# Shared-key attention: VectorE's residual with its row statistics placed behind the first half's normalisation

## The chip, the cores and the metric

The kernel runs on 1 core of one Trainium2 chip. The metric is device time in microseconds (us). TensorE (PE) multiplies and transposes into PSUM, VectorE (DVE) and ScalarE (ACT) read PSUM, GpSimd (POOL) works in SBUF alone, SyncE (SP) issues the transfers.

## The reference, cut to what matters

The program is two gated cross-attention layers with feed-forward layers, on 32 batches of 256 rows by 256 columns. Both cross-attention blocks share one key and one value among 16 heads of width 16:

```
x = x + tanh(g) * attention(layernorm(x), ctx)     # per batch
attention: q = h @ Wq ; k, v = src @ Wk, src @ Wv  # k, v: 256 x 16, shared by the heads
           out = softmax(q_head @ k.T) @ v ; out @ Wo
```

In layer 0 the keys come from every row of the context (stage A). In layer 1 each query first picks its nearest context row by a largest score, and keys and values come from the picked rows (stage C). Stage B, a quantised feed-forward layer, lies between them; a causal attention (D) and a mixture of four experts (E) follow.

## The kernel before, in words

Stages A and C are one function, `mqa`, called with kind "A" or "C". Each engine runs its own program; semaphores join them. A loop goes over the batches, and every engine has a written order of items for one step, in the strings `PAIR_PE`, `PAIR_ACT` and `PAIR_DVE` (lines 35 to 46). A step i works on several batches at once: prep items `p0` to `p5` for batch i+2 (transpose of the normalised rows, query, key and value products, in C the nearest row as well), scores of batch i+1 whose row maxima DVE takes (`s0` to `s15`), the transposed scores and exponentials of batch i (`x`, `t0` to `t15`), and the closing items of batch i and i-1. A name with a minus belongs to batch i-1.

The closing items of a batch are these. `v0`, `v1-`: the exponentials times the values on PE, copied out by ACT. `T0`, `T1-`: PE transposes that copy back (line 899), and DVE divides it by the softmax sums (`half`: reciprocal at line 702, two products at line 707). `OT-`: transposition of the whole result. `PR-`: the output product on PE (line 911), and on DVE, in `post`, the residual: one scalar_tensor_tensor of 128x512 which reads the product from PSUM and updates the rows of `x_all` (line 718), then a wait for that instruction itself, then two bn_stats that give the row statistics of the next layer norm (line 721).

`NM0`, `NM1-`: the row maxima reach the transposed scores. When DVE has taken `s0` to `s7` (or `s8` to `s15`), POOL splits the negated maxima into three bf16 parts (lines 511 to 518), PE transposes them (line 918), ACT copies them (line 620), and a matmul adds them to the transposed scores (line 863). PE's `x0` to `x7` each hold, for two slots, the transposed scores (line 855), the plain scores for the row maxima (line 840), and that addition. There are 16 slots, and plain and transposed scores each rotate through three PSUM banks. A plain score therefore waits for the maximum taken two slots before; the first ones of a step wait for `s14` and `s15` of the step before.

All other items of PE (`p`, `v`, `T`, `OT-`, `PR-`, `NM`) go through two work banks in turn, in the order of `PAIR_PE`. An item can start on PE when the reader of the item two places before has freed the bank. PE's order around the end of a step is:

```
A:  ... x6 PR- x7 T0 | x0 NM1- v1- x1 p0 ...
C:  ... x6 v0 NM0 PR- x7 T0 | x0 p0 NM1- x1 ...
```

So the next item on the bank of `PR-` is the next step's `NM1-` in A and its `p0` in C; the bank of `T0` goes to `v1-` in A and to `NM1-` in C. The reader of `PR-` is line 718, the reader of `T0` is line 707. The item `NM1` in DVE's order issues nothing. `post` is called with the step i and works on batch i-1; the statistics are read only when the stage is over.

Of the kernel before, what the change touches and what calls it, by code (L numbers as in the profile page):

```python
# [27 lines left out]
def sl(i, n):  # L28
# [12 lines left out]
    "C": "t0 t1 p0 NM1- t2 t3 p1 t4 t5 t6 t7 v1- t8 t9 p4 p3 t10 t11 p5 OT- t12 t13 v0 NM0 t14 t15",  # L41
}
PAIR_DVE = {
    "A": "s0 s1 s2 s3 s4 s5 T1- s6 s7 NM0 s8 s9 N p2 s10 s11 s12 s13 PR- s14 s15 NM1 T0",
    "C": "s0 s1 s2 s3 s4 s5 p2 s6 s7 NM0 s8 s9 T1- s10 s11 p5 N s12 s13 PR- s14 s15 NM1 T0",
}


# [2492 lines left out]
```

## Time and profile before

| What | us |
|---|---|
| median of 3 runs (4288.26 to 4291.33) | 4288.39 |
| profiled execution | 4295.33 |
| its span, first to last instruction | 4293.5 |
| PE busy in the span | 3882.2 (90%) |
| DVE busy | 2342.1 (55%) |
| ACT busy | 1992.5 (46%) |
| POOL busy | 1007.8 (23%) |

Stage A takes roughly 40 to 820 us of the span and stage C 1240 to 2165 us. Matmuls overlap in the records, so a busy PE is not a PE at its peak. The granted clock of TensorE over the whole span is 0.940 of full speed.

### The profile page before, as it was taken

The numbers are of one execution on the slowest core, as the hardware profiler recorded it, in microseconds if no ns is written. First come the engines' busy times: TensorE is split into PE (matmuls) and PEld (weight loads), VectorE is DVE, ScalarE is ACT, GpSimd is POOL, SyncE is SP. The second block draws the span as 40 slices with busy tenths as digits, with TensorE's granted clock in tenths as the row PEclk, the third lists the DMA queues.
The fourth block names the chain that finished last, engine by engine and source line by source line (L and its number), as shares of the span: only waits on it lengthen the run. The fifth ranks groups of instructions, "written<-read, shape, count | busy, mean of one in ns | idle before, by whom it ended". The sixth has DMA issues, their size and how long they took to land. (4 is left out here: it accounts for less than half of the span.)

```text
span 4293.5 us, 80917 instructions
## 1 busy us (share of the span) xinstructions
PE 3882.2 (90%) x25940; PEld 2738.1 (64%) x25962; DVE 2342.1 (55%) x5373; ACT 1992.5 (46%) x3548; POOL 1007.8 (23%) x2672
## 2 busy tenths in 40 slices
PE   5999999656669999999979999999899999999999
PEld 3555555344456655556546666666688888888888
DVE  5555555589956666666546666666533333333333
ACT  2555555488835555555535555555423223232232
POOL 2333333100012222222235555555200000000000
PEclk9999999888868999999879999999899999999999
DMA  4222222100011111111100000000201000000000
GB/s 138 69 67 65 69 64 72 39 1 0 0 39 54 58 56 58 55 59 59 42 10 21 20 20 20 20 20 25 91 15 30 15 29 15 15 29 15 29 15 15
DMA packets 150008, 164.20 MB, mean 38 GB/s; under 512 B 18192, under 2 KB 139024, under 8 KB 149904
## 3 DMA queue, kind: packets, MB, share of 16 engines
q1 hardware_dynamic: 149904, 162.85, 11.9%
q8 instruction: 61, 1.00, 0.1%
q14 instruction: 43, 0.35, 0.0%
HBM read 104.06 MB, written 58.72 MB: 38 GB/s over the span
## 5 line engine op out<-in xcount | busy, mean ns | idle before, releaser
L693 DVE TENSOR_REDUCE a_neg_max<-psum 128x2 f32<-128x512 f32 x512 | 329.3, 686 | 236.6 <-PE psum L840 234.1
L693 DVE TENSOR_REDUCE c_neg_max<-psum 128x2 f32<-128x512 f32 x512 | 327.8, 684 | 138.4 <-PE psum L840 135.9
L591 ACT ACTIVATE c_exps<-psum 128x512 f32<-128x512 f32 x512 | 278.0, 595 | 250.8 <-PE psum L863 250.7
L1376 DVE TENSOR_REDUCE d_neg_max<-psum 128x2 f32<-128x256 f32 (+1 forms) x512 | 261.2, 552 | 201.7 <-PE psum L1515 199.5
L591 ACT ACTIVATE a_exps<-psum 128x512 f32<-128x512 f32 x512 | 278.0, 595 | 140.9 <-PE psum L863 140.4
L1277 ACT ACTIVATE d_exps<-psum 128x512 f32<-128x512 f32 (+1 forms) x512 | 223.4, 488 | 227.2 <-PE psum L1542 225.6
L2467 PE MATMUL psum<-e_hidden_l,e_e_l_high 128*128 128x512 f32 x1024 | 320.9, 394 | 0.0
L2408 DVE SCALAR_TENSOR_TENSOR e_y<-psum,wts,e_y 128x192 f32<-128x192 f32 x256 | 107.0, 418 | 246.6 <-PE psum L2486 246.6
L2467 PEld LDWEIGHTS psum<-e_hidden_l,e_e_l_high 128*128 128x128 f32 x1024 | 192.9, 188 | 45.1
L450 POOL TENSOR_TENSOR c_pool_dump<-c_pool_hold 128x1 f32<-128x1 f32 x288 | 56.0, 194 | 648.6 <-PE psum L882 297.7
L1515 PE MATMUL psum<-d_k_by_parity,d_q_high_low 32*128 32x256 f32 (+1 forms) x1536 | 207.8, 374 | 0.0
L1539 PE MATMUL psum<-d_q_by_parity,d_k_stationary 32*128 32x512 f32 (+1 forms) x1536 | 205.2, 370 | 0.0
L2467 PE MATMUL psum<-e_hidden_l,e_e_l_low 128*128 128x512 f32 x512 | 202.0, 394 | 0.0
L2373 DVE CAST e_hidden_l<-e_hidden_f 128x512 fp32r<-128x512 f32 x160 | 70.9, 443 | 235.8 <-ACT e_hidden_f L2271 235.8
L2271 ACT ACTIVATE e_hidden_f<-psum 128x512 f32<-128x512 f32 x160 | 94.6, 599 | 223.4 <-PE psum L2467 223.2
L2486 PE MATMUL psum<-e_out_weights,e_hidden_e_up 128*128 128x192 f32 x1024 | 169.1, 326 | 0.0
L2486 PEld LDWEIGHTS psum<-e_out_weights,e_hidden_e_up 128*128 128x128 f32 x1024 | 166.1, 190 | 0.0
L450 POOL TENSOR_TENSOR a_pool_dump<-a_pool_hold 128x1 f32<-128x1 f32 x288 | 56.4, 196 | 459.1 <-ACT a_q L571 181.1
L2467 PE MATMUL psum<-e_xt,e_e_w_high 128*128 128x512 f32 x512 | 160.5, 394 | 0.0
L882 PE MATMUL psum<-a_exps,a_v_ones 128*32 128x512 f32 x1024 | 158.5, 748 | 0.6 <-issue 0.6
L855 PE MATMUL psum<-c_q_stacked,c_k_stationary 48*128 48x512 f32 x512 | 152.0, 538 | 3.1 <-ACT c_exps L591 1.8
L855 PE MATMUL psum<-a_q_stacked,a_k_stationary 48*128 48x512 f32 x512 | 149.0, 510 | 4.3 <-ACT a_exps L591 3.0
(385 smaller groups left out, 9358.5 us busy)
## 6 DMA issues: line engine op xcount, KB each, us to landing
a_q_stacked<-q_high_low SPq DMA_DIRECT2D x384, 64.0 KB, 2.3
c_q_stacked<-q_high_low SPq DMA_DIRECT2D x384, 64.0 KB, 2.3
q_high_low<-a_q_high_low SPq DMA_DIRECT2D x32, 512.0 KB, 2.7
q_high_low<-c_q_high_low SPq DMA_DIRECT2D x32, 512.0 KB, 2.7
x_all<-in_x_dram SPq DMA_DIRECT2D x4, 2048.0 KB, 16.0
a_ctx<-in_ctx_t_dram SPq DMA_DIRECT2D x32, 256.0 KB, 2.8
c_ctx<-in_ctx_t_dram SPq DMA_DIRECT2D x32, 256.0 KB, 2.8
x_rows<-d_x SPq DMA_DIRECT2D x32, 256.0 KB, 2.2
```

Of the source, the lines that this page charges most:

```text
L450: g.tensor_tensor(POOL_DUMP[:, k:k + 1], POOL_HOLD[:], POOL_HOLD[:], ALU.add)
L591: s_.activation(EX[:, exp_slot(t)], st_bank[bank(n, t)], ACT.Exp).then_inc(exp_done, 1)
L693: v.tensor_reduce(NM[:, h % 2, :, 2 * e + h // 2, m], sc_bank[bank(n, u)].rearrange("p (t k) -> p t k", t=2), AX.X, ALU.max, negate=True). ...
L855: mm(st_bank[bank(n, u)], KB[rows, n, c * P:(c + 1) * P], QST[rows, n, 4 * m + 2 * h:4 * m + 2 * h + 2].rearrange("p h q -> p (h q)"), sta ...
L882: i = mm(w_bank[f][32 * r:32 * r + 32, :], VP[:, n, k, :], EX[:, 8 * half + 4 * k + r, :], start=k == 0, stop=k == 1)
L1277: s_.activation(EX[:, 4 * m + r, cols], st_bank[bank(n, t)][:, 0:256 if k else 512], ACT.Exp).then_inc(exp_done, 1)
L1376: v.tensor_reduce(NM[:, :, t, r, m], sc_bank[bank(n, u)][:, 0:512 if t else 256].rearrange("p (e k) -> p e k", e=2), AX.X, ALU.max, negate ...
L1515: i = mm(out, QS[rows, n, x, m, t * P:(t + 1) * P], KE[rows, y, m, :, 0:keys], start=False, stop=k == 2, skip_group_check=True)
L1539: mm(out, KT[rows, x, m, c * P:(c + 1) * P], QE[rows, y, m, :, first:S], start=False, stop=False, skip_group_check=True)
L2408: v.scalar_tensor_tensor(Y[:, t, M0:D], ob[m % 2], self.WTS[:, sl(4 * g + t, 1), e], Y[:, t, M0:D], ALU.mult, ALU.add).then_inc(o_used, 1)
L2467: i = mm(ring[at % RING], WT[name][x][:, cc, b * P:(b + 1) * P], rhs, start=cc == 0 and k == 0, stop=cc == chunks[name] - 1 and k == 2)
L2486: i = mm(ob[m % 2], PLAIN[src][:, cc, t * P:(t + 1) * P], WO[name][:, cc], start=cc == 0, stop=cc == 3)
```

## The change

DVE's item `PR-` goes from between `s13` and `s14` to the end of the step, behind `T0`. The orders of PE, ACT, POOL and SP are as before, and no instruction is added or removed.

```
 PAIR_DVE = {
-    "A": "s0 s1 s2 s3 s4 s5 T1- s6 s7 NM0 s8 s9 N p2 s10 s11 s12 s13 PR- s14 s15 NM1 T0",
-    "C": "s0 s1 s2 s3 s4 s5 p2 s6 s7 NM0 s8 s9 T1- s10 s11 p5 N s12 s13 PR- s14 s15 NM1 T0",
+    "A": "s0 s1 s2 s3 s4 s5 T1- s6 s7 NM0 s8 s9 N p2 s10 s11 s12 s13 s14 s15 NM1 T0 PR-",
+    "C": "s0 s1 s2 s3 s4 s5 p2 s6 s7 NM0 s8 s9 T1- s10 s11 p5 N s12 s13 s14 s15 NM1 T0 PR-",
 }
```

## Rows read from the trace of the kernel before

**Rows 1.** Busy time by stretch: stages A, C, D, two steps of A, two low-clock stretches.

```profile
core 0: us, PE busy (x) PEld busy (x) DVE busy (x) ACT busy (x) POOL busy (x), PEclk, DMA share, GB/s
112.00:787.20 675.20, 627.77 (x4270) 374.52 (x4271) 397.67 (x808) 380.34 (x721) 246.03 (x716) 0.94 0.21 66
1315.62:2080.22 764.60, 719.17 (x4730) 457.31 (x4729) 465.94 (x1094) 393.90 (x732) 207.58 (x677) 0.94 0.18 58
2260.00:3040.00 780.00, 772.62 (x7987) 493.54 (x7985) 482.25 (x1102) 431.43 (x926) 433.53 (x977) 1.00 0.06 21
226.90:250.63 23.73, 22.13 (x150) 12.98 (x150) 13.72 (x28) 13.17 (x25) 8.63 (x25) 0.93 0.20 66
345.47:367.50 22.03, 20.39 (x150) 12.76 (x150) 13.82 (x29) 13.16 (x25) 8.70 (x25) 1.00 0.22 71
255.65:259.05 3.40, 3.40 (x16) 0.48 (x15) 0.06 (x1) 0.60 (x1) 0.19 (x1) 0.50 0.22 67
1702.90:1706.30 3.40, 3.40 (x15) 2.38 (x13) 1.30 (x3) 1.91 (x4) 0.09 (x1) 0.50 0.26 75
```

**Rows 2.** PE's waits in stage A, 112 to 787 us: total, times, longest.

```profile
PE psum L918 <- POOL a_neg_max_parts L518: 36.7, 29, 1.5
PE psum L840 <- DVE a_neg_max L693: 7.9, 28, 0.4
```

**Rows 3.** PE's waits in stage C, 1315 to 2080 us.

```profile
PE psum L918 <- POOL c_neg_max_parts L518: 17.8, 28, 1.0
PE psum L840 <- DVE c_neg_max L693: 7.7, 26, 0.4
```

**Rows 4.** Timeline of DVE, end of a step of A: start, length, instruction, idle before.

```profile
250.63 0.75 DVE L718 SCALAR_TENSOR_TENSOR x_all<-psum,tanh_gates,x_all 128x512 f32 x1 [0.99 <-PE psum L911]
251.53 0.75 DVE L721 BATCH_NORM_STATS2 row_stats<-x_all  x2
252.20 1.27 DVE L693 TENSOR_REDUCE a_neg_max<-psum 128x2 f32<-128x512 f32 x2
253.39 0.25 DVE L702 RECIPROCAL a_rec<-psum 128x16 f32<-128x16 f32 x1
253.76 0.49 DVE L707 TENSOR_TENSOR a_o<-psum,a_rec 128x128 f32<-128x128 f32 x2
```

**Rows 5.** Timeline of PE at the same place of stage A.

```profile
250.75 0.40 PE L840 MATMUL psum<-a_k_moving,a_q_stacked 48*128 48x256 f32 x4
251.32 0.66 PE L899 MATMUL psum<-ident_f,a_o_raw 128*128 128x128 f32 x4
253.18 0.49 PE L863 MATMUL psum<-a_neg_max_t,max_row_select 64*128 64x512 bf16 x2
255.22 0.40 PE L918 MATMUL psum<-ident_b,a_neg_max_parts 128*128 128x128 bf16 x4 [1.54 <-POOL a_neg_max_parts L518]
255.54 3.59 PE L882 MATMUL psum<-a_exps,a_v_ones 128*32 128x512 f32 x16
```

**Rows 6.** Timeline of PE, the same products four steps later.

```profile
350.37 1.92 PE L882 MATMUL psum<-a_exps,a_v_ones 128*32 128x512 f32 x16
```

**Rows 7.** Timeline of POOL at the place of rows 4: first and last of six.

```profile
253.55 0.20 POOL L450 TENSOR_TENSOR a_pool_dump<-a_pool_hold 128x1 f32<-128x1 f32 x1 [5.09 <-DVE a_neg_max L693]
254.80 0.27 POOL L518 TENSOR_TENSOR a_neg_max_parts<-a_neg_max_rest,a_neg_max_parts 128x16 bf16<-128x16 f32 x1
```

**Rows 8.** Timeline of PE, end of a step of C.

```profile
1725.47 0.40 PE L840 MATMUL psum<-c_k_moving,c_q_stacked 48*128 48x256 f32 x4
1727.90 0.49 PE L863 MATMUL psum<-c_neg_max_t,max_row_select 64*128 64x512 bf16 x2
1728.32 0.66 PE L775 MATMUL psum<-ident_f,c_xn 128*128 128x128 f32 x4
1729.93 0.39 PE L918 MATMUL psum<-ident_b,c_neg_max_parts 128*128 128x128 bf16 x4 [0.95 <-POOL c_neg_max_parts L518]
1730.26 0.80 PE L855 MATMUL psum<-c_q_stacked,c_k_stationary 48*128 48x512 f32 x2
1730.85 0.63 PE L840 MATMUL psum<-c_k_moving,c_q_stacked 48*128 48x256 f32 x4
```

**Rows 9.** Timeline of DVE at the same place of stage C.

```profile
1726.93 1.27 DVE L693 TENSOR_REDUCE c_neg_max<-psum 128x2 f32<-128x512 f32 x2
1729.13 1.29 DVE L693 TENSOR_REDUCE c_neg_max<-psum 128x2 f32<-128x512 f32 x2 [0.15 <-POOL c_neg_max_rest L513]
```

## The prediction, made before the changed kernel was run

> **What bounds the kernel now.** I read the page for shares, then busy time by stretch, then PE's waits by stage, then the timelines of one step's end. PE is the bound: in A and C it is busy 93% and 94% of the stretch, the others at most 61% [rows 1]. So only what PE waits for, and the clock it runs at, count. In A its waits are for POOL's split maxima (36.7 us in 29 waits) and for DVE's maxima (7.9 in 28) [rows 2]; in C the same two, 17.8 and 7.7 [rows 3]. All sit at the end of a step. The reader should see the reason in rows 4: DVE stands idle 0.99 us for the output product, runs the residual and its statistics from 250.63 to 252.20, and only then takes the maxima `s14` and `s15`, although their scores had left PE at 251.15 [rows 5]. POOL starts at 253.55, ends at 255.07 [rows 7], and PE starts the transposition at 255.22 after 1.54 us idle [rows 5].
>
> The second thing to see is the clock. The stages A and C show 0.94 granted, stage D 1.00 [rows 1]. The low stretches come right behind this idle time: 255.65 to 259.05 is at 0.50 (1.2 GHz instead of 2.4), and the `v1-` products in it take 3.59 us [rows 5] against 1.92 us in a step without a fall [rows 6]. A step with a fall lasts 23.73 us, one without 22.03 [rows 1], so a fall costs 1.70 us. Over A the loss is 0.06 x 675.2 = 40.5 us, about 24 falls in 29 steps; over C 0.06 x 764.6 = 45.9 us, about 27 falls in 28 [rows 1]. In D, where PE is busy 99%, there are none.
>
> **The change, part by part.** No instruction is added, none removed, nothing on PE, ACT, POOL or SP moves, so no transfer is passed. Three DVE instructions (0.75 and twice 0.41 us) move past `s14`, `s15` and `T0`'s three.
>
> *Removed: the wait and the block ahead of `s14`.* In A, `s14` starts at about 251.20, when its scores are there, instead of 252.20: 1.00 us earlier, and `s15` ends at 252.47 instead of 253.47. POOL's chain of 1.6 us (253.47 to 255.07) then ends at 254.07, and 0.15 later, as now, PE could start `NM1-`: 254.22.
>
> *Added: a bank freed late.* `NM1-` in A also needs the bank of `PR-`, now freed behind `T0`. `T0`'s scores of PSUM are ready at 251.98 [rows 5], so DVE goes on without a wait: reciprocal 252.39, products 252.76 to 253.25, residual 253.25 to 254.05 (a gap of up to 0.05 and its 0.75 [rows 4]), bank free for PE at 254.1 to 254.2. That is the same moment as POOL's, so neither hides a gain of the other. `NM1-` starts at 254.2 against 255.22: 1.0 us per step. Queued behind it on PE is everything (`v1-`, `x1`); `v1-` needs the bank of `T0`, free at 253.25. On DVE the statistics now stand ahead of the next `s0`, which ends at about 255.55 instead of 255.1; `x1` needs it after `v1-`, at about 256.8, so this is covered by 1.2 us; without `v1-` between it would cost. Bounds for this term: 0 if the residual is released only when it was (a bank free at 255.1), 1.28 us, the mean wait of rows 2 (36.7/29), if all goes. I take 1.0, as the rows of the step give it. 30 steps have both the residual and the maxima: 30 us.
>
> In C the bank of `PR-` goes to `p0`, which now starts at 1728.32 behind `x0` [rows 8]. New times, counted from the scores at 1725.87 in the same way: `s14` 1725.92 (1726.93 now [rows 9]), `s15` to 1727.19, `T0` 1727.1 to 1727.97, residual to 1728.75 or 1728.87, `p0` 1728.9, 0.55 us *later* than now. POOL is ready at 1728.8, so `NM1-` follows `p0` at once (0.45 behind its start), at 1729.3 against 1729.93, and `x1` at 1729.65 against 1730.26. But `x1`'s second plain score needs `s0`, and `s0` comes behind the statistics, not at 1729.13 as now [rows 9]: it ends at 1728.8 + 0.15 + 0.35 + 0.33 + 0.68 = 1730.3. At full clock that score would now start at 1730.26 + 0.34 + 0.11 = 1730.7, so the step gains about 0.35 us. In the steps of the other parity `x0` waits for `s14` and `s15` now (the 26 waits of line 840 [rows 3]); there `p0` keeps its moment, since `x0` moves up by 1 us and the bank doesn't, and the rest is the same sum: 0.35. Bounds: -0.2 (the bank another 0.55 late) and 0.94, the mean of rows 3 ((17.8 + 7.7)/27). With 30 steps: 10 us.
>
> *The clock.* PE's idle in front of `NM1-` in A falls from 1.54 to about 0.5 us. What is left between the last score product and `v1-` is the end of `x0` (253.67) to 254.5 instead of 255.54. The nearest rows are the step of 22.03 us, whose idle was the same as its neighbours', and stage D without falls at 1% idle. So falls need such a gap, and a smaller gap gives fewer, but no row says how many. Bounds: 0 and all (40.5 and 45.9 us). In A two thirds of the idle time go: I take 85% of the falls, 34 us. In C one idle time of 0.9 us in front of `p0` takes the place of 0.95 in front of `NM1-`, but from `x7` to `x1` it is 0.6 us less: I take 60%, 28 us.
>
> The Trainium skill (TensorE: Matmul & The Clock Gate, section Part 1: The HAM clock gate) advises to model the ramp penalty as less than 1% of a kernel's span and not to fit to it. By that rule the clock would hold under 43 us in all and the sum could lose no more there; the rows show 86 us, 2.0% of the span, so I let the rows decide.
>
> Sum: 30 + 10 + 34 + 28 = 102 us off 4295.33 (span 4293.5 and 1.8 around it) gives 4193 for an execution like the profiled one. That one lies 6.9 us over the median, so the forecast is 4186 on the scale of the median. Stages B, D, E keep their work. B's clock varies too, which can shift by a few us either way.
>
> **The rivals.**
>
> *The gaps shrink and the clock falls as before (0.18).* The 40 us of waits go, the 86 of the clock stay: 4288 - 40 = 4248. For it: in C a new idle time in front of `p0` of nearly the same length, and transpositions instead of products on both sides. Against it: the gap is shorter in both stages. The Trainium skill (same page, section A second HAM failure mode: psum-queue depth-cycling) tells of a kernel whose clock goes up and down because PE idles briefly and often between groups of matmuls while it changes PSUM banks. That would be this case, and D's rows speak against it.
>
> *The wait only changes its name (0.07).* In A the residual's bank is as late as POOL's parts are now: it needs 1 us more than I count between `T0`'s products and the release. In C `p0` then loses 1.5 us where `NM1-` has 0.95 to give. About 4280 to 4292, within 0.2%. Against it: DVE's chain holds only instructions with known lengths in rows 4.
>
> *Slower: `x1` waits for the row maxima in C (0.05).* The residual's block of 1.57 us (250.63 to 252.20) used to fill DVE's idle time ahead of `s14`, and now stands between `T0` and `s0`. `s0` starts at 1729.13 now; if it starts over 0.9 us later than that instead of my 0.5, `x1`'s scores come later than they do, and the idle time moves behind `x1` begun, where the clock stays low. Each 0.5 us past that point costs 15 us over 30 steps, and with all falls kept and A's gain halved by late maxima it gives 4300. Against it: the 3 DVE instructions are 1.6 us, of which 1.0 is won back ahead of `s14`.
>
> **How the numbers follow.** Forecast 0.70, the others as given. Within the forecast the least is all waits and falls gone: 4288.4 - 40 - 86 = 4162; the most is a third of the falls gone, 4288 - 40 - 29 = 4220. The range reaches over the first rival to 4255 and leaves out the other two and a sliver at each end. A measurement of this kernel tells about 0.2% (8.6 us) from no change. Faster by more holds forecast and first rival and a little of the second: 0.90; within it 0.06; slower 0.04.
>
> **What would show each step.** In A: `s14` at 0.05 us behind the last score product, PE's wait at line 918 down from 1.54 to about 0.5 us with either POOL or line 718 as releaser, steps of 21.0 us where the clock doesn't fall. In C: an idle time of 0.6 to 0.9 us in front of line 775 released by line 718, none in front of line 918, steps of about 27.0 us with a fall (764.6/28 = 27.3 now [rows 1], less 0.35) and 25.3 without. Granted clock of A 0.98 to 1.00, of C 0.97 or more. I am wrong if the clock of A and C stays at 0.94 (first rival), if line 918 still waits 1.5 us (second), or if line 840 in `x1` waits for DVE by more than 0.5 us (third).

## The result and the profile after

The changed kernel takes 4178.91 us (median of 4 runs, 4175.73 to 4179.55) against 4288.33 us before. The ratio is 0.9742, 95% interval 0.9726 to 0.9759: 109 us faster, where 102 us and 4186 us were forecast. The profiled execution took 4179.52 us, its span is 4177.7 us, the granted clock over it 0.960 against 0.940.

Busy time by stretch of the kernel after, with columns as in [rows 1]: stage A, stage C, stage D, two successive steps of A, two successive steps of C.

```profile
core 0: us, PE busy (x) PEld busy (x) DVE busy (x) ACT busy (x) POOL busy (x), PEclk, DMA share, GB/s
111.94:727.28 615.34, 589.82 (x4270) 367.68 (x4269) 397.90 (x809) 380.62 (x722) 246.28 (x717) 0.99 0.23 72
1304.67:1992.93 688.26, 651.40 (x4536) 417.62 (x4535) 445.87 (x1052) 378.48 (x702) 198.07 (x649) 1.00 0.19 62
2160.00:2920.00 760.00, 754.48 (x7794) 482.20 (x7792) 470.37 (x1073) 421.49 (x905) 422.27 (x951) 1.00 0.06 21
305.14:326.25 21.11, 19.98 (x147) 12.57 (x146) 13.74 (x29) 13.18 (x25) 8.72 (x26) 1.00 0.23 75
326.25:347.31 21.06, 20.51 (x154) 13.01 (x151) 13.83 (x29) 13.13 (x25) 8.64 (x26) 1.00 0.23 75
1687.31:1712.91 25.60, 24.48 (x174) 15.76 (x173) 16.57 (x40) 13.95 (x26) 7.38 (x25) 1.00 0.20 62
1712.91:1738.31 25.40, 23.89 (x167) 15.26 (x166) 16.56 (x41) 14.06 (x26) 7.31 (x25) 1.00 0.20 62
```

The reader should see three things against [rows 1]. First, the same 4270 matmuls of A take 615.34 us instead of 675.20, and C's steps 25.5 us instead of 27.3. Second, the granted clock went from 0.94 to 0.99 in A and to 1.00 in C: the falls behind the end of a step are nearly gone. Third, a step of A without a fall went from 22.03 to 21.06 and 21.11 us, so the shorter wait is there as well.

PE's waits of the kernel after, in total, times, longest. The first line is from 27 steps of A (133.08 to 708.85 us), the three others are from 26 steps of C (1304.67 to 1967.65):

```profile
PE psum L918 <- POOL a_neg_max_parts L518: 21.2, 27, 1.0
...
PE psum L775 <- DVE x_all L718: 14.4, 26, 0.8
PE psum L911 <- ACT c_o_raw L600: 13.4, 26, 0.6
PE psum L840 <- DVE c_neg_max L693: 2.2, 12, 0.2
```

In A the wait in front of `NM1-` is 0.79 us on average (21.2/27) where it was 1.27 [rows 2], and the wait for DVE's maxima at line 840 has left the list. Two kinds of step alternate in A. Before, `NM1-` waited 1.54 us in one kind, and 1.02 us in the other, where `x0` had also waited for line 840; after, it waits 0.55 and 1.03 us, and `x0` waits in neither. In C the wait for POOL at line 918 [rows 3] is gone, and a new one stands where the prediction put it: line 775, which is `p0`, waits for line 718, the residual that frees its bank.

The timeline of DVE and of PE at the end of a step of C, kernel after:

```profile
1736.33 1.29 DVE L693 TENSOR_REDUCE c_neg_max<-psum 128x2 f32<-128x512 f32 x2 [3.74 <-PE psum L840]
1738.31 0.74 DVE L718 SCALAR_TENSOR_TENSOR x_all<-psum,tanh_gates,x_all 128x512 f32 x1
1739.20 0.75 DVE L721 BATCH_NORM_STATS2 row_stats<-x_all  x2
1739.97 2.49 DVE L693 TENSOR_REDUCE c_neg_max<-psum 128x2 f32<-128x512 f32 x4
...
1739.11 0.66 PE L775 MATMUL psum<-ident_f,c_xn 128*128 128x128 f32 x4 [0.29 <-DVE x_all L718]
1739.60 0.39 PE L918 MATMUL psum<-ident_b,c_neg_max_parts 128*128 128x128 bf16 x4
1739.92 0.50 PE L855 MATMUL psum<-c_q_stacked,c_k_stationary 48*128 48x512 f32 x2
1740.25 0.28 PE L840 MATMUL psum<-c_k_moving,c_q_stacked 48*128 48x256 f32 x1
1740.72 0.50 PE L840 MATMUL psum<-c_k_moving,c_q_stacked 48*128 48x256 f32 x3 [0.19 <-DVE c_neg_max L693]
1740.94 0.51 PE L863 MATMUL psum<-c_neg_max_t,max_row_select 64*128 64x512 bf16 x2
1741.38 1.99 PE L801 MATMUL psum<-c_xnt,c_wq 128*128 128x256 f32 x8
```

The residual ends at 1739.05 and `p0` starts 0.06 us later. `s0` runs from 1739.97 to 1740.65, and the second plain score of `x1` starts at 1740.72, behind it. From `x1`'s first matmul to the next item (line 801) it is 1.46 us here, and 1.28 in the steps of the other kind.

### The profile page after: what moved, and what is told of

The parts are those of the page before. It is cut to its first block and busy times, and to the rows that moved or that the text cites. A ratio compares the mean times of both kernels' runs of the same rounds, so it can differ in the third digit from the quotient of the medians.

```text
span 4177.7 us, 80939 instructions
## 1 busy us (share of the span) xinstructions
PE 3795.5 (91%) x25962; PEld 2699.5 (65%) x25962; DVE 2340.3 (56%) x5373; ACT 1994.3 (48%) x3548; POOL 1008.1 (24%) x2672
## 5 line engine op out<-in xcount | busy, mean ns | idle before, releaser
L1144 POOL TENSOR_TENSOR d_pool_dump<-d_pool_hold 128x1 f32<-128x1 f32 x320 | 62.1, 194 | 367.1 <-PE psum L1542 141.2
L840 PE MATMUL psum<-c_k_moving,c_q_stacked 48*128 48x256 f32 x1024 | 140.9, 306 | 8.1 <-DVE c_neg_max L693 5.8
```

The costliest lines, as they stand in the source:

```text
L840: i = mm(sc_bank[bank(n, u)][:, t * S:(t + 1) * S], QST[rows, n, 4 * m + h, t * P:(t + 1) * P], KA[rows, n], start=True, stop=True, skip_g ...
```

## The experiments

Two theories stood against each other. **Two terms:** the change shortens PE's wait (some 40 us by the sum), and, since the clock falls behind this idle time, the shorter wait also removes falls at 1.7 us each. **Waits alone:** only the length of the waits counts, and the clock falls for another reason. The ratios are each to the kernel before on the same chip.

**1. The wait filled, not shortened.** On the kernel before, PE runs products whose result the transpositions overwrite, before it waits for POOL. This is fill_a; fill_c has `kind in "C"` and four products, fill_ac both.

```
                         m = int(x[2])
-                        pe.wait_ge(nm_step, 8 * at(s, 1 - m)[0] + 4 * m + 4)
                         f = use(s, x)
+                        if m == 1 and kind in "A":
+                            for _ in range(8):
+                                mm(w_bank[f][:, 0:2 * P], self.IDB[:], self.SEL2[:].rearrange("p k c -> p (k c)"), start=True, stop=True)
+                        pe.wait_ge(nm_step, 8 * at(s, 1 - m)[0] + 4 * m + 4)
```

> The kernel before, with PE's wait in front of NM1- in stage A filled: eight products of 128x256 in bf16, whose result the transpositions overwrite. The waits stay as they are. Theory (the change gained about 40 us by shorter waits and the rest by TensorE's clock, which falls behind this idle time): the falls of stage A go, steps last 22.0 us instead of 23.7, some 40 us off, about 4248 us. Rival (only the length of the waits counts, and the clock falls for another reason): no gain, 4288 us, or up to 10 us slower where the products outlast the wait.

> The kernel before, with four products of 128x256 in bf16 on PE ahead of its wait for the split maxima in front of NM1-, in stage C alone. All waits stay. Theory (in C the clock is most of the gain, 46 of 56 us): falls go from most steps, which then last 25.7 us instead of 27.3: 30 to 45 us off, ratio 0.990 to 0.993. Rival (C's falls went because products moved together, not because PE was busier): no gain, ratio 1.000, or a few us slower as the four products outlast the short wait of every second step.

> The kernel before with both fillings: eight products in A, four in C, ahead of the wait in front of NM1-. No order is changed and every wait stays. Theory (the two stages' clocks are apart): the sum of both single fillings, ratio 0.976. Rival (the gains overlap, as one stage's end sets the other's start): ratio 0.981 or above.

Measured: fill_a 4245.39 us, ratio 0.9881 (0.9865 to 0.9898); fill_c 4243.68 us, 0.9881 (0.9864 to 0.9897); fill_ac 4204.34 us, 0.9793 (0.9777 to 0.9810). The kernel before, 27 steps of A and 26 steps of C:

```profile
133.90:766.36 632.46, 589.18 (x3998) 352.27 (x3996) 371.12 (x754) 355.61 (x675) 233.98 (x675) 0.94 0.21 68
1370.20:2080.22 710.02, 667.10 (x4370) 424.80 (x4369) 432.51 (x1014) 363.75 (x676) 190.74 (x624) 0.94 0.18 58
```

fill_a, the same steps of A and of C:

```profile
130.85:725.72 594.87, 579.64 (x4214) 365.10 (x4212) 370.94 (x754) 355.62 (x675) 233.54 (x675) 1.00 0.22 72
1323.38:2026.09 702.71, 661.97 (x4370) 420.84 (x4369) 432.12 (x1014) 363.67 (x676) 190.08 (x624) 0.95 0.18 58
```

fill_c, the same steps:

```profile
134.28:763.27 628.99, 587.75 (x3998) 352.13 (x3996) 371.07 (x754) 355.47 (x675) 233.69 (x675) 0.94 0.21 68
1362.79:2030.06 667.27, 637.87 (x4474) 406.57 (x4473) 432.29 (x1014) 363.68 (x676) 190.07 (x624) 1.00 0.19 61
```

In fill_a PE does 216 matmuls more in A (4214 against 3998) and the stretch is 37.6 us shorter: steps of 22.0 us, granted clock 1.00. In fill_c it does 104 more in C, and the stretch is 42.7 us shorter. DVE and POOL are busy for the same time.

The edit has a second part, which the expectations left out: PE's wait for its bank (in `use`) now stands ahead of its wait for POOL, in both stages, so also in the stage that gets no products. PE's wait in C, the kernel before and fill_a (its line 921 is line 918 before):

```profile
PE psum L918 <- POOL c_neg_max_parts L518: 16.8, 26, 1.0
...
PE psum L921 <- POOL c_neg_max_parts L518: 14.6, 26, 1.0
```

From the end of POOL's last instruction to the transposition it is 0.13 us before and 0.06 in fill_a. With 0.08 us less wait per step, C of fill_a has 22 falls in 26 steps instead of 26 and takes 702.71 instead of 710.02 us. In A of fill_c the wait is 32.0 instead of 34.0 us, one fall is missing, and the stretch is 3.5 us shorter. So the stage without products is the fair comparison for what the products do: 34.1 us in A (628.99 to 594.87) and 35.4 in C (702.71 to 667.27), by added work alone. The falls are thus caused by PE's idle time at the end of the step, and each is a real cost; waits alone is refuted.

The order of the two waits also fits the misses of the expectations. fill_a gained 51 us and not 41, of which 7.3 are in C; fill_c gained 51 where 30 to 45 were expected, with no fall left in 26 steps and 3.5 us from A. fill_ac was expected at the sum of the two, 0.976, which lies outside its interval: the sum counts these 10.8 us twice, and without them it is 0.9787, inside.

**2. The wait put back by steps.** On the changed kernel, POOL's chain in front of `NM1-` of stage A gets n more one-column additions, n = 4 and 8:

```
                     pool.wait_ge(nm_step, done + 2)
                     hold(10 + m)
+                    for k in range(8 if m == 1 and kind == "A" else 0):
+                        hold(12 + k)
```

> The changed kernel with four more one-column additions on POOL in the chain of the split maxima of the second half in stage A, about 0.13 us each, so that NM1- starts some 0.5 us later. Theory: 30 x 0.5 = 16 us for the wait, and some of the lost falls of the clock come back, 5 to 15 of them at 1.7 us: 4203 to 4220 us. Rival (waits alone): 4195 us and still about 4 falls in A.

> As the kernel with four, but eight additions: NM1- in stage A some 1.05 us later, nearly where it stood before the change. Theory: 32 us for the wait and about 20 falls more at 1.7 us: about 4245 us, granted clock of A back at 0.94 to 0.95. Rival (waits alone): 4211 us with the clock of A at 0.98 or 0.99.

Measured: delay4 4216.79 us, ratio 0.9809 (0.9792 to 0.9825), and delay8 4249.54 us, 0.9894 (0.9877 to 0.9910). Against the 0.9742 of the change that is 29 and 65 us given back. The same 27 steps of A, kernel with four, then with eight additions, and the wait of each (lines 920 and 520 there are 918 and 518 before):

```profile
141.54:755.71 614.17, 575.54 (x3996) 350.84 (x3995) 371.14 (x756) 355.70 (x675) 248.54 (x784) 0.95 0.21 69
...
PE psum L920 <- POOL a_neg_max_parts L520: 37.1, 27, 1.6
```

```profile
140.20:784.55 644.35, 590.27 (x3997) 353.52 (x3995) 371.11 (x756) 355.40 (x675) 265.17 (x892) 0.93 0.20 66
...
PE psum L920 <- POOL a_neg_max_parts L520: 52.5, 27, 2.2
```

The falls of the granted clock in the first 29 steps of A, counted in each trace, against the mean wait in front of `NM1-` (with that for `s14` and `s15` in the kernel before):

| Kernel | mean wait, us | falls in 29 steps | us per step |
|---|---|---|---|
| change | 0.79 | 4 | 21.32 |
| change, 4 additions | 1.37 | 19 | 22.75 |
| before | 1.55 (34.0 + 7.9 in 27) | 24 | 23.42 |
| change, 8 additions | 1.94 | 29 | 23.86 |

The wait of four additions is 0.58 us longer and would cost 16 us in 27 steps; the stretch is 38 us longer than that of the change, and these steps have 14 falls more. With eight it is 31 us of wait and 69 of time. So the step costs 2.2 to 2.4 times what the wait does. The run with eight came at 65 us, where 66 had been expected (4245 against 4179).

**3. One stage at a time.** The change in the order of A alone, and of C alone.

```
PAIR_DVE = {
-    "A": "... s12 s13 PR- s14 s15 NM1 T0",
+    "A": "... s12 s13 s14 s15 NM1 T0 PR-",
     "C": "... s12 s13 PR- s14 s15 NM1 T0",
```

> The change in stage A's order alone. Theory (the two stages gain apart, A by 1 us of wait per step and by some 20 falls of the clock fewer): about 60 us off, ratio 0.986, stage C as before with a fall in every step. Rival (the loss of one stage's falls depends on when the other starts): well off 60 us.

> The change in stage C's order alone. Theory: steps of C 25.4 and 25.6 us in turn without a fall against 27.3, about 50 us off, ratio 0.988; A as before. Rival: C's falls go only when A's work has changed, under 20 us off.

Measured: A alone 4226.53 us, ratio 0.9842 (0.9826 to 0.9858); C alone 4241.03 us, 0.9880 (0.9863 to 0.9896). The losses of 1.58% and 1.20% add up to 2.78%, the change has 2.58%, which is within the intervals; A alone gained some 68 us where about 60 were expected. In the traces the stages are apart: with A alone, 26 steps of C last 709.92 us at 0.94; with C alone, 27 steps of A last 634.08 us at 0.94, and the 26 of C 662.78 us, the same as the 662.98 of the change. A alone had one fall in 29 steps where the full change had four, with the same instructions up to there. So the last few falls are not settled by the program and vary from one execution (or chip) to another.

**4. What is left in C.** The residual is split in two items. The read of PSUM (line 718) stands right behind `s15`, so that the bank of `p0` is free early. The two bn_stats stand in the next step behind `s1` (split_late) or still at the end (split_end).

```
-    "C": "s0 s1 s2 s3 ... s14 s15 NM1 T0 PR-",
+    "C": "s0 s1 RT- s2 s3 ... s14 s15 PR- NM1 T0",     # split_late, A alike
+    "C": "s0 s1 s2 s3 ... s14 s15 PR- NM1 T0 RS-",     # split_end, A alike
...
-                    freed(dve, s, "PR-")
+                def row_stats(s, back):
+                    b = s[0] - 1 - back
+                    freed(dve, at(s, -back), "PR-")
                     for t in range(2):
                         v.bn_stats(...)
```

> The changed kernel with the residual split: the scalar_tensor_tensor stands right behind s15, ahead of T0, and its two bn_stats go into the next step behind s1. Theory: in C p0 no longer waits for the residual (0.29 and 0.89 us in the two parities), and x1 no longer for s0 (0.18): about 0.5 us in 30 steps, 15 us; in A nothing, as POOL's chain ends no earlier: about 4163 us. Rival (the wait for the residual hides behind POOL's chain, which ends at the same time in C too): within 5 us of 4179.

> The changed kernel with the residual right behind s15, ahead of T0, and its two bn_stats still at the end of the step, ahead of the next s0. It tells the two parts of the split apart. Theory: p0's wait for the residual in C goes (0.29 and 0.89 us), but x1 waits longer for s0, about 0.5 us, so about half of the split's gain: ratio 0.970 to 0.971. Rival (the statistics ahead of s0 cost nothing): ratio 0.9675 as with the statistics in the next step.

Measured: split_late 4156.04 us, ratio 0.9676 (0.9660 to 0.9692); split_end 4169.76 us, 0.9708 (0.9692 to 0.9724). split_end came as expected. split_late gained 28 us over the change, where 15 to 16 were expected: 19.2 in the 26 steps of C, and 3.5 in 27 steps of A, which had two falls instead of four. The 26 steps of C in the change, in split_end and in split_late (line 926 there is 918 before):

```profile
1304.67:1967.65 662.98, 627.73 (x4369) 402.34 (x4368) 430.34 (x1015) 364.42 (x676) 190.81 (x625) 1.00 0.19 62
```

```profile
1306.49:1961.46 654.97, 630.42 (x4371) 401.11 (x4369) 426.19 (x1016) 362.25 (x677) 190.18 (x624) 1.00 0.19 63
```

```profile
1300.05:1943.80 643.75, 621.33 (x4371) 399.51 (x4369) 427.30 (x1016) 361.00 (x677) 190.23 (x624) 1.00 0.20 64
...
PE psum L926 <- POOL c_neg_max_parts L518: 3.8, 13, 0.3
```

So the late bank costs 0.31 us per step of C (8.0 us in 26), and the statistics ahead of `s0` 0.43 (11.2 in 26). PE's timeline in split_late shows `x1` without the stall (lines 863, 848 and 871 there are 855, 840 and 863 before):

```profile
1475.54 0.50 PE L863 MATMUL psum<-c_q_stacked,c_k_stationary 48*128 48x512 f32 x2
1475.87 0.45 PE L848 MATMUL psum<-c_k_moving,c_q_stacked 48*128 48x256 f32 x4
1476.11 0.44 PE L871 MATMUL psum<-c_neg_max_t,max_row_select 64*128 64x512 bf16 x2
1476.48 1.99 PE L809 MATMUL psum<-c_xnt,c_wq 128*128 128x256 f32 x8
```

That is 0.94 us against the 1.46 of the change in the same kind of step (0.90 against 1.28 in the other), though the profile there shows only 0.19 as a wait. The four plain scores start in pairs, in this step within 0.17 us of each other; the two of a pair work on different rows of PE (0 to 47 and 64 to 111) and overlap. In the change one of them waits for `s0`, and the four start at 1740.25, 1740.72, 1740.72 and 1740.94: the first and the last run alone, and the four take 0.97 us instead of 0.45. In A the split changed nothing: its wait in front of `NM1-` is 21.0 us in 27, against 21.2, still for POOL. There the late bank hides behind POOL's chain: in one step of the change the residual ends at 326.99, POOL at 327.16.

**5. Both together.** split_late with three of the filling products ahead of `NM1-` in A, with the same edit as above.

> The kernel with the residual split (statistics in the next step), and three of the filling products ahead of NM1- in stage A. Theory: the last few falls of A go at 1.7 us each, about 5 us less than the split kernel, ratio 0.966. Rival (a third of a microsecond of products is too little or delays NM1-): ratio 0.9675 as the split kernel, or above.

Measured: 4142.82 us, ratio 0.9647 (0.9631 to 0.9663), the fastest kernel here. A's 27 steps:

```profile
133.28:700.23 566.95, 557.69 (x4077) 350.60 (x4076) 368.67 (x755) 354.44 (x676) 234.17 (x675) 1.00 0.23 75
```

No fall is left in A or in the 26 steps of C. Against split_late (572.23 us for these steps) that is 5.3 us, of which two falls make about 3.4; the edit also has the order of the two waits from experiment 1. The intervals of the two ratios touch, so by the times alone the last step is not settled; the profile shows it in A.

## Why the prediction was right, and where it was off

- **The bound.** Right: PE's wait and clock decided, and in A DVE, ACT and POOL are busy as long as before (397.90, 380.62 and 246.28 us against 397.67, 380.34 and 246.03).
- **A, the wait.** 1.0 us per step was forecast; steps without a fall went from 22.03 to 21.06 and 21.11, so 0.95. `NM1-` waits for POOL, and the bank comes free just before. The idle time left is not 0.5 in every step but 0.55 and 1.03 us in turn. The prediction read the step with 1.54 us alone. In the other kind the wait stays near 1.0 us, and the gain is the wait for line 840 that left `x0`, so that `x0` and the end of the wait moved up together. That both kinds gain about 1 us was not worked out, and the size is in part luck.
- **A, the clock.** 34 us forecast, from 24 falls to 4 measured: 20 x 1.7 = 34 us.
- **C, the wait.** This step failed in size. 0.35 us per step was forecast, and fall-free steps went from 25.66 (667.27/26 in fill_c; the four steps of C without a fall in fill_a, which have no filling, give the same) to 25.50: some 0.16 us, 4 to 5 us in all instead of 10. The mechanism was as described (`p0` late, line 918 without wait, `x1` behind `s0`), but the stall in `x1` was taken as 0.25 us, and it is 1.46 - 0.94 = 0.52 us in one kind of step, 1.28 - 0.90 = 0.38 in the other, and by the stretches of split_end and split_late 0.43 on average. I had counted the start of one score and not that the matmuls paired with it lose their overlap.
- **C, the clock.** This step failed in size too, and by more: 60% of 45.9 us, 28 us, was forecast, and all of it went. Over 26 steps no fall is left, as in fill_c, where the stretch is 42.7 us shorter. I reasoned that one idle time of 0.9 us in front of `p0` takes the place of 0.95 in front of `NM1-`, and counted two fifths of the falls as staying. In sum PE's waits for POOL and DVE in these steps went from 0.94 us per step (16.8 + 7.7 in 26) to 0.64 (14.4 + 2.2), and the falls from 26 to none; in fill_a, at 0.86 (14.6 + 7.7), there were 22. What kept the last falls away in C, the smaller sum or the place of the wait, no run here tells apart.
- **The sum.** 29 + 34 + 5 + 46 = 114 us by stretch. The spans differ by 115.8 us, and the medians by 109, since the profiled execution of before lay 7 us above its median. The errors of the two terms of C, 5 us too much and 18 too little, went against each other in part, so that the total came nearer than its terms.
- **The rivals.** That the falls stay in spite of a shorter wait was given 0.18; no run shows it, and fill_a and fill_c show the opposite. That the wait only changes its name came true for C's `p0` alone (14.4 us in 26 steps), not for the sum. The slower case has its place in the trace: `x1` waits for `s0`. Its sign was a wait of more than 0.5 us at line 840; the profile shows 0.19, but by the length of `x1` the stall cost 0.52 us in such a step.

The Trainium skill (TensorE: Matmul & The Clock Gate, section Part 1: The HAM clock gate) puts the ramp penalty below 1% of a typical kernel's span. That figure stands there with the warm-up at a kernel's start, and the prediction took it for the sum of all falls. The trace shows a fall in 24 of 29 steps of A, and fill_a and fill_c each took 1.2% off the time.

The Trainium skill (TensorE: Matmul & The Clock Gate, section A second HAM failure mode: psum-queue depth-cycling) gives brief and frequent idle times between groups of matmuls as the reason for a clock that goes up and down. Experiments 1 and 2 agree: with a mean wait of 0.79, 1.37, 1.55 and 1.94 us there were 4, 19, 24 and 29 falls in 29 steps, and work in the wait took them away. The prediction named this section with the rival in which the falls stay, and set D's rows against it. D has no such waits, so its rows say nothing against it.

## What to carry to other kernels

Look at the granted clock of a stage before pricing a wait of TensorE in it. Here, where the clock fell behind a recurring wait of 0.8 to 1.9 us, a tenth of a microsecond of wait was worth 0.22 to 0.24 us. Cheap products put into the wait show in one run how much of it is the clock; a filling that also changes the order of waits needs a comparison of its own. An item that only reads PSUM to free a bank should be apart from what follows it on the same rows (here statistics that nobody needs), so that the first can go early and the second into the engine's idle time. Where matmuls run in pairs on two row groups, a wait of one of them can cost more than the idle time that the profile shows (here 0.52 against 0.19 us).

## What the runs showed of the hardware

With a mean wait of 1.55 us per step of 23.4 us TensorE dropped to 1.2 GHz for a stretch in 24 of 29 steps; with 0.79 us it was 4, with 1.37 us 19. Filling the wait with 216 small products over 27 steps, which finished nothing sooner, made the stretch 5% shorter (594.87 against 628.99 us with the same order of waits). A step of C that was delayed at one of four paired 48x256 scores took 0.52 us longer for these items, while the idle time in the profile was 0.19 us. PE's next transposition followed the residual's end by 0.06 us where the bank was what it waited for (1739.05 to 1739.11). And where PE waits for its bank and for POOL one after the other, the order showed: with the wait that ends last standing last, the transposition in C came 0.06 us behind POOL's last instruction (fill_a), and 0.13 us with the two the other way round (before).
